# The 192 context rows in chunks of 128 and 64, with low and high parts of the 64 stacked in one tile

**Profiler page.** One profiled execution on the slowest core, in us unless ns is written; L12 is line 12 of the kernel. 1 busy time (PEld: TensorE's weight loads), 2 busy tenths in 40 slices (PEclk: granted clock), 3 DMA queues, 4 the chain that ended last, 5 costly groups with the idle time before them and its releaser, 6 DMA issues.

```text
span 768.0 us, 22695 instructions
## 1 busy us (share of the span) xinstructions
PE 711.1 (93%) x7218; PEld 597.3 (78%) x7219; DVE 595.5 (78%) x1431; ACT 448.3 (58%) x905; POOL 369.6 (48%) x337
## 2 busy tenths in 40 slices
PE   8798989898989897888999899998999999999995
PEld 6566776767676766787888788998998899989984
DVE  6787999889898988877578877767777677777763
ACT  3687889888888886777665343344433333333321
POOL 3586547878888887434336332231330433223323
PEclk9898999999999999988999999999999999999998
DMA  8653444645454545564336422454227423222313
GB/s 230 199 144 98 111 132 123 176 124 174 122 176 114 157 106 184 187 194 162 81 54 183 73 51 48 97 140 125 44 50 254 69 42 55 45 52 41 55 16 40
DMA packets 68720, 86.92 MB, mean 113 GB/s; under 512 B 7200, under 2 KB 61728, under 8 KB 68448
## 3 DMA queue, kind: packets, MB, share of 16 engines
q1 hardware_dynamic: 55120, 67.63, 30.4%
q0 software_dynamic: 13520, 18.23, 13.7%
HBM read 44.25 MB, written 29.00 MB: 95 GB/s over the span
## 4 chain that ended last, share of the span: by engine, by line
PE 52%; POOL 16%; DVE 10%; issue 9%; ACT 8%; DMA 2%; DVEq 1%; ACTq 0%; POOLq 0%; SPq 0%
PE psum L1051 47%; POOL expert_rows L728 4%; POOL stage L717 3%; PE psum L1134 2%; ACT arena L904 2%; PE psum L1178 1%; POOL arena L685 1%; DVE arena L1547 1%; PE psum L1074 1%; POOL arena L736 1%; ACT arena L922 1%; DVE late L1701 1%; DMA out<-v_y,y_idx 1%; DVE v_z L1672 1%; DVE neg_max L1647 1%
## 5 line engine op out<-in xcount | busy, mean ns | idle before, releaser
L980 ACT ACTIVATE late<-psum,b_s 128x256 f32<-128x256 f32 (+1 forms) x320 | 124.9, 450 | 139.3 <-PE psum L1051 139.2
L1051 PE MATMUL psum<-arena,late 128*128 x1728 | 194.6, 273 | 1.0 <-DVE late L1701 0.6
L1051 PE MATMUL psum<-v_z,w_hi 128*128 128x256 f16 (+1 forms) x1248 | 186.9, 262 | 4.2 <-DVE v_z L1681 3.9
L1051 PEld LDWEIGHTS psum<-arena,late 128*128 128x128 f16 x1728 | 168.7, 98 | 21.2 <-issue 1.8
L1051 PE MATMUL psum<-v_z,w_lo 128*128 128x256 f16 x496 | 135.5, 273 | 0.0
L1051 PEld LDWEIGHTS psum<-v_z,w_hi 128*128 x1248 | 116.6, 98 | 17.4 <-issue 6.0
L798 POOL DMA_INDIRECT acc_rows<-v_y,y_idx x36 | 58.0, 1611 | 132.9 <-DVE v_y L1727 108.7
L798 POOL DMA_INDIRECT out<-v_y,y_idx x34 | 54.1, 1591 | 125.6 <-DVE v_y L1727 85.2
L1701 DVE TENSOR_TENSOR late<-late 128x512 f16<-128x512 f32 x144 | 98.5, 692 | 6.2 <-ACT late L993 2.1
L904 ACT ACTIVATE arena<-psum,neg_max 128x512 f32<-128x512 f32 x128 | 88.2, 690 | 11.8 <-DVE neg_max L1647 11.8
L1647 DVE TENSOR_REDUCE neg_max<-psum 128x1 f32<-128x512 f32 x128 | 87.1, 681 | 10.1 <-PE psum L1051 9.0
(11 more groups left out here) (245 smaller groups left out, 1190.2 us busy)
## 6 DMA issues: line engine op xcount, KB each, us to landing
arena<-arena SPq DMA_DIRECT2D x96, 128.0 KB, 2.4
rows_r<-expert_rows SPq DMA_DIRECT2D x32, 260.0 KB
stage<-in_w1T SPq DMA_DIRECT2D x16, 512.0 KB, 5.9
arena<-in_x SPq DMA_DIRECT2D x8, 512.0 KB, 4.3
late<-in_x SPq DMA_DIRECT2D x8, 512.0 KB, 4.9
late<-in_w2T SPq DMA_DIRECT2D x8, 512.0 KB, 5.4
acc_rows<-late SPq DMA_DIRECT2D x8, 512.0 KB, 3.0
stage<-in_w2T SPq DMA_DIRECT2D x8, 512.0 KB, 5.2
```

Of the source, the lines that this page charges most:

```text
L980: last = act.activation(hid[:, m, cols], bank_h[m][:, cols], ACT.Gelu, bias=b1_s[:, bass.ds(e * HC + 2 * m + i, 1)], scale=1.0 / W_SCALE)
L1051: last = pe.matmul(dst, a, b_, start=start and i == 0, stop=stop and i == len(pairs) - 1)
```

**Old kernel.**

- median of 3 runs (lowest, highest): 768.72 us (767.2, 770.43)
- profiled execution, its span: 769.73 us, 768.0 us
- busy over the span: PE, DVE, ACT, POOL: 93%, 78%, 58%, 48%
- 160 to 220 us, busy of 60 us: PE, DVE, ACT, POOL: 55.24, 52.58, 51.42, 46.99 us
- 220 to 280 us, the same: 55.67, 53.42, 52.13, 50.53 us
- chain that ended last, 60 to 150 us, PE line 1051: 34.1%
- chain, 150 to 215 us, the largest shares: issue 22.1%, POOL L717 14.2%, POOL L728 12.1%
- chain from 15.12 us: q and v products of batch 0: 7.07 us, 36 products

**Task.**

```python
def reference(x, ctx_768, g_xattn, g_ffn, ...):      # x (8, 512, 256), ctx (8, 512, 192), float32
    q = layernorm(x) @ Wq.T                          # Wq (256, 256)
    k, v = ctx @ Wk.T, ctx @ Wv.T                    # Wk, Wv (256, 192)
    a = softmax(qh @ kh.T * 64 ** -0.5)              # per batch, 4 heads of 64, 512 keys
    x = x + tanh(g_xattn) * ((a @ vh) @ Wo.T + bo)
    z = layernorm(x)
    gates = top-2 of softmax(LN(z) @ router_w.T + router_b), normalised      # 8 experts
    expert_e(z) = gelu(LN_e(z) @ W1_e.T + b1_e) @ W2_e.T + b2_e              # hidden 1024
    return x + tanh(g_ffn) * sum_e gates_e * expert_e(z)
```

**Modification.** The chunks become 128 and 64 rows. The 64 rows are loaded twice, into partitions 0 to 63 and 64 to 127 of the second chunk, for the context and for the weights of k and v. The high part of the context is taken of all 128 partitions; then the low part of the first copy is written over its own high part in place, and the low part of the first chunk into a tile of its own. So the second chunk's context tile holds low parts below and high parts above: one product of 128 rows with the high weights gives low by high and high by high, and one of 64 rows with the low weights gives the third. A k or v tile takes three products and these two. Each context load becomes three transfers, and each of the loads of Wk and Wv too.

```diff
--- before.py
+++ after.py
@@ -44,7 +44,7 @@
     T = B * S
     NT_TOK = S // P
     DC = D // P
-    KVP = DKV // 2
+    KV2 = DKV - P
     HC = H // P
     NT = FULL_TILES + MIXED_TILES + PAIRS
     HALVES_AT = FULL_TILES + MIXED_TILES
@@ -56,11 +56,10 @@
     UNITS = NT_TOK * HEADS
     HDS = HD + 1
     QSCALE = float(HD) ** -0.5
-    assert D == 256 and S == 512 and HD == 64 and H == 1024 and UNITS == 16 and HEADS == 4
+    assert D == 256 and S == 512 and HD == 64 and H == 1024 and UNITS == 16 and HEADS == 4 and KV2 == P // 2
 
     x_v = x.rearrange("b (j p) d -> b p j d", p=P)
     out_v = out.rearrange("b s d -> (b s) d")
-    ctx_v = ctxT.rearrange("b (c p) s -> b p c s", p=KVP)
     w1_v = w1T.rearrange("e (c p) h -> (e c) p h", p=P)
     w2_v = w2T.rearrange("e (s c p) d -> (e s) p c d", p=P, s=2)
     rows_dram = nc.dram_tensor("expert_rows", (E * REGION + TILE, ROW), F32, kind="Internal").ap()
@@ -110,7 +109,7 @@
         x_in = take(NT_TOK * D * 4).rearrange("p (j d) -> p j d", j=NT_TOK)
         ctx_in = take(2 * S * 4).rearrange("p (c s) -> p c s", c=2)
         ctx_hi = take(2 * S * 2, F16).rearrange("p (c s) -> p c s", c=2)
-        ctx_lo = take(2 * S * 2, F16).rearrange("p (c s) -> p c s", c=2)
+        ctx_lo = take(2 * S * 2, F16).rearrange("p (c s) -> p c s", c=2)[:, 0, :]
         xT_hi = take(DC * S * 2, F16).rearrange("p (c s) -> p c s", c=DC)
         xT_lo = take(DC * S * 2, F16).rearrange("p (c s) -> p c s", c=DC)
         BEFORE_QK = used[0]
@@ -142,8 +141,8 @@
         stage = [sb(f"stage{i}", [P, H]) for i in range(2)]
         wqo = sb("wqo", [P, 4 * DC * D], F16)
         wq_hi, wq_lo, wo_hi, wo_lo = [wqo[:, i * DC * D:(i + 1) * DC * D].rearrange("p (c n) -> p c n", c=DC) for i in range(4)]
-        wk_hi, wk_lo = sb("wk_hi", [KVP, 2, D], F16), sb("wk_lo", [KVP, 2, D], F16)
-        wv_hi, wv_lo = sb("wv_hi", [KVP, 2, D], F16), sb("wv_lo", [KVP, 2, D], F16)
+        wk_hi, wk_lo = sb("wk_hi", [P, 2, D], F16), sb("wk_lo", [P, 2, D], F16)
+        wv_hi, wv_lo = sb("wv_hi", [P, 2, D], F16), sb("wv_lo", [P, 2, D], F16)
         z_next = [wqo[:, i * DC * TILE:(i + 1) * DC * TILE].rearrange("p (c n) -> p c n", c=DC) for i in range(2)]
         w2_stage = [stage[0][:, :], stage[1][:, :], late[:, 0:1024], late[:, 1024:2048]]
         w2_first = [late[:, 2048:3072], zr_stage]
@@ -443,7 +442,11 @@
         def proj_stage(name):
 
             at = 0 if name in "kq" else 2 * D
-            return (stage[1], KVP, slice(at, at + 2 * D)) if name in "kv" else (stage[0], P, slice(at, at + 2 * D))
+            return stage[1 if name in "kv" else 0], slice(at, at + 2 * D)
+
+        def stacked_parts(dst, src):
+
+            return [(dst[:, 0, :], src[0:P, :])] + [(dst[i * KV2:(i + 1) * KV2, 1, :], src[P:P + KV2, :]) for i in range(2)]
 
         def rows_sent_by(b):
 
@@ -456,11 +459,14 @@
         @block.sync
         def _(sp):
             sp.dma_start(x_in, x_v[0]).then_inc(x_loaded, 16)
-            sp.dma_start(ctx_in[0:KVP], ctx_v[0]).then_inc(ctx_loaded, 16)
+            for dst, src in stacked_parts(ctx_in, ctxT[0]):
+                sp.dma_start(dst, src).then_inc(ctx_loaded, 16)
 
             for name, w in (("k", WkT), ("q", WqT), ("v", WvT), ("o", WoT)):
-                buffer, rows, cols = proj_stage(name)
-                sp.dma_start(buffer[0:rows, cols].rearrange("p (c n) -> p c n", c=2), w.rearrange("(c p) n -> p c n", p=rows)).then_inc(proj_in[name], 16)
+                buffer, cols = proj_stage(name)
+                chunks = buffer[:, cols].rearrange("p (c n) -> p c n", c=2)
+                for dst, src in stacked_parts(chunks, w) if name in "kv" else [(chunks, w.rearrange("(c p) n -> p c n", p=P))]:
+                    sp.dma_start(dst, src).then_inc(proj_in[name], 16)
             sp.dma_start(gx[:, :], bc(g_xattn, P)).then_inc(small_in, 16)
             sp.dma_start(gf[:, :], bc(g_ffn, P)).then_inc(small_in, 16)
             sp.dma_start(tanh_bo[:, :], bc(bo, P)).then_inc(small_in, 16)
@@ -481,7 +487,8 @@
                     sp.wait_ge(ctx_hi_done, b + 1)
                     sp.wait_ge(ctx_lo_done, b + 1)
                     settle(sp)
-                    sp.dma_start(ctx_in[0:KVP], ctx_v[b + 1]).then_inc(ctx_loaded, 16)
+                    for dst, src in stacked_parts(ctx_in, ctxT[b + 1]):
+                        sp.dma_start(dst, src).then_inc(ctx_loaded, 16)
                 final = b == B - 1
                 for n in w1_pieces(b)[:2]:
                     load_w1(n)
@@ -682,7 +689,8 @@
 
             def ctx_low(b):
                 pool.wait_ge(ctx_hi_done, b + 1)
-                pool.tensor_tensor(ctx_lo[0:KVP], ctx_in[0:KVP], ctx_hi[0:KVP], ALU.subtract).then_inc(ctx_lo_done, 1)
+                pool.tensor_tensor(ctx_hi[0:KV2, 1, :], ctx_in[0:KV2, 1, :], ctx_hi[0:KV2, 1, :], ALU.subtract)
+                pool.tensor_tensor(ctx_lo, ctx_in[:, 0, :], ctx_hi[:, 0, :], ALU.subtract).then_inc(ctx_lo_done, 1)
 
             def residual(b):
 
@@ -825,11 +833,11 @@
         @block.scalar
         def _(act):
             def ctx_high(b):
-                act.wait_ge(ctx_loaded, 16 * (b + 1))
+                act.wait_ge(ctx_loaded, 48 * (b + 1))
 
                 if not (isinstance(b, int) and b == 0):
                     act.wait_ge(side_mm, (b - 1) * 16 if not isinstance(b, int) else max((b - 1) * 16, 8))
-                act.activation(ctx_hi[0:KVP], ctx_in[0:KVP], ACT.Copy).then_inc(ctx_hi_done, 1)
+                act.activation(ctx_hi[:, :, :], ctx_in[:, :, :], ACT.Copy).then_inc(ctx_hi_done, 1)
 
             def side(step, b, par):
 
@@ -1075,21 +1083,19 @@
                 elif kind in ("q", "k"):
                     if step.name == "k0":
                         pe.wait_ge(ctx_lo_done, b + 1)
+                    cols, pairs = slice(c * P, (c + 1) * P), []
                     if kind == "q":
-                        w, a, rows = (wq_hi, wq_lo), (xT_hi, xT_lo), P
+                        for k in range(2):
+                            pairs += three(wq_hi[:, k, cols], wq_lo[:, k, cols], xT_hi[:, k, :], xT_lo[:, k, :])
                     else:
-                        w, a, rows = (wk_hi, wk_lo), (ctx_hi, ctx_lo), KVP
-                    pairs = []
-                    for k in range(2):
-                        cols = slice(c * P, (c + 1) * P)
-                        pairs += three(w[0][:, k, cols], w[1][:, k, cols], a[0][0:rows, k, :], a[1][0:rows, k, :])
+                        pairs += three(wk_hi[:, 0, cols], wk_lo[:, 0, cols], ctx_hi[:, 0, :], ctx_lo)
+                        pairs += [(wk_hi[:, 1, cols], ctx_hi[:, 1, :]), (wk_lo[KV2:P, 1, cols], ctx_hi[KV2:P, 1, :])]
                     last = products(dst, pairs)
                 elif kind == "v":
                     for i in range(2):
                         toks = slice((2 * c + i) * P, (2 * c + i + 1) * P)
-                        pairs = []
-                        for k in range(2):
-                            pairs += three(ctx_hi[0:KVP, k, toks], ctx_lo[0:KVP, k, toks], wv_hi[:, k, :], wv_lo[:, k, :])
+                        pairs = three(ctx_hi[:, 0, toks], ctx_lo[:, toks], wv_hi[:, 0, :], wv_lo[:, 0, :])
+                        pairs += [(ctx_hi[:, 1, toks], wv_hi[:, 1, :]), (ctx_hi[KV2:P, 1, toks], wv_lo[KV2:P, 1, :])]
                         last = products(dst[:, i * D:(i + 1) * D], pairs)
                 elif kind == "out":
                     for i in range(2):
@@ -1356,17 +1362,18 @@
                 x_stats(0, j)
 
             def split_projection(name, hi, lo):
-                buffer, rows, cols = proj_stage(name)
+                buffer, cols = proj_stage(name)
                 i = "kqvo".index(name)
-                v.wait_ge(proj_in[name], 16)
-                v.tensor_scalar(hi[:, :, :].rearrange("p c n -> p (c n)"), buffer[0:rows, cols], W_SCALE, None, ALU.mult).then_inc(proj_hi, 1)
+                v.wait_ge(proj_in[name], 48 if name in "kv" else 16)
+                v.tensor_scalar(hi[:, :, :].rearrange("p c n -> p (c n)"), buffer[:, cols], W_SCALE, None, ALU.mult).then_inc(proj_hi, 1)
                 v.wait_ge(proj_hi, i + 1)
-                v.scalar_tensor_tensor(out=lo[:, :, :].rearrange("p c n -> p (c n)"), in0=buffer[0:rows, cols], scalar=W_SCALE,
+                v.scalar_tensor_tensor(out=lo[:, :, :].rearrange("p c n -> p (c n)"), in0=buffer[:, cols], scalar=W_SCALE,
                                        in1=hi[:, :, :].rearrange("p c n -> p (c n)"), op0=ALU.mult, op1=ALU.subtract).then_inc(proj_lo, 1)
 
             split_projection("k", wk_hi, wk_lo)
             v.wait_ge(ctx_hi_done, 1)
-            v.tensor_tensor(ctx_lo[0:KVP], ctx_in[0:KVP], ctx_hi[0:KVP], ALU.subtract).then_inc(ctx_lo_done, 1)
+            v.tensor_tensor(ctx_hi[0:KV2, 1, :], ctx_in[0:KV2, 1, :], ctx_hi[0:KV2, 1, :], ALU.subtract)
+            v.tensor_tensor(ctx_lo, ctx_in[:, 0, :], ctx_hi[:, 0, :], ALU.subtract).then_inc(ctx_lo_done, 1)
```

**Effect.** The edit cost 0.52% of the run time.

| | before | after |
|---|---|---|
| median of 20 runs each (lowest, highest) | 769.97 us (765.53, 772.08) | 773.62 us (768.92, 777.56) |
| ratio to before, 95% interval | | 1.0052 [1.0032, 1.0073] |
| profiled execution, its span | 769.73 us, 768.0 us | 777.47 us, 775.7 us |
| PE busy over the span | 711.1 us | 714.5 us |
| PE instructions | 7218 | 7170 |

The kernel became slower by 0.5%, about 4 us. The two profiled executions lie further apart than the medians: that of the changed kernel, 777.47 us, is 3.9 us above its median, that of before is at its median. The busy time of TensorE over a whole execution says little at this size: a kernel with the same products as before (its first loads cut, see the experiments) showed 706.3 us.

A forecast was written before the change was run, and what follows sets the result against it. TensorE was taken to bound only early batches and attention's end, a GpSimd loop the middle. A 2.5 us gain less 0.6 us GpSimd and about 1 us start gave about 1 us net: 768.7 to 767.7 us, range 763 to 771.5.

The forecast's parts named there:

- a batch loses two products of k and four of v: k and v steps: products saved at 0.22 us (k) and 0.11 us (v), 0.87 us a batch, 7.0 us over eight batches.
- TensorE does not set the pace of the middle batches: Attention, about 133 to 289 us: chain loops through GpSimd, period 38.8 us, no k or v step; saved 0.87 us becomes waiting.
- The gain on the path: Where TensorE is on the chain: one batch 0.87, two k steps 0.43, two v steps 0.44, start about 0.8: 2.5 us.
- The last term: Start of the kernel: v products saved, 4 of the 36 that took 7.07 us, about 0.8 us gained.
- GpSimd: 0.15 us a batch: GpSimd's context subtraction in the loop, 2.15 us, becomes two of 1.15 us: 0.15 us a batch, 0.6 us over four.
- The start: Start of the kernel: four transfers more are issued ahead of the weights of q, costing about 1 us.
- The way to the other side that was named: Extra transfers delay the first k step and placing of k and q by 2 us; doubled context loads delay w1: 771 us.

**Why the prediction was wrong.**

**The result.** 767.7 us was predicted (763 to 771.5), a gain of 1 us. The median was 773.62 us, ratio 1.0052 [1.0032, 1.0073]: slower, outside the range. The cause is the one product of 64 rows in each tile: it costs TensorE 0.2 us more than a product of 96 or 128 rows, where the product that the change removes had cost 0.22 us in a k tile and 0.11 us in a v tile.

**The step that failed: "a batch loses two products of k and four of v: 2 x 0.22 + 4 x 0.11 = 0.87 us".** A tile of k or v takes five products where it took six, and the prediction priced the five like the six of the old tile, 0.22 us (512 columns, k) and 0.11 us (256 columns, v) each, though one of them has 64 rows. In a k step the 64-row product is started 0.31 us after the one before and the next 0.32 us after it, against 0.22 between products of 96 or 128 rows; the loads of its weights and of those of the product behind start only with their own product, and not beneath the running one. Each such product costs 0.2 us more, six times a batch. A k step stayed at 1.28 us (before 1.30), and a v step grew from 1.32 to 1.50 us: 0.32 us a batch more.

**The main cause, shown from both sides.** With the last product of each tile taken over all 128 rows and everything else of the change kept, the kernel took 768.08 us, ratio to before 0.9969 [0.9954, 0.9984]: 6.4 us of the changed kernel's time hang on the 64-row products. With the kernel before left as it was and only its last product cut from 96 to 64 rows, which is less work, it took 775.06 us, ratio 1.0065 [1.0042, 1.0088]. With only the v tiles' last product widened it took 766.60 us, 0.9956 [0.9934, 0.9977]: with the k tiles left at 64 rows, all of the loss is gone, so the v tiles carry it.

**What held: TensorE does not set the pace of the middle batches.** The prediction said that from about 133 to 289 us a loop through GpSimd, 38.8 us long, turns a saving into waiting. TensorE's work in one such period differed by 1.85 us between four kernels (before, changed, changed with 128 rows throughout, before with 64-row products) and the period by 0.21. The margin on the other side is small: in the kernel before with 64-row products TensorE was busy for 36.71 of 38.84 us, and from 180 to 210 us the chain ran through TensorE.

**The gain on the path: 2.5 us was counted, and that this comes near what was measured is partly luck.** Outside that loop the prediction counted a batch, a pair of k steps, two v steps and the v products of the start. With 128 rows throughout, so that the five products are as dear as it assumed, the kernel was 0.31% faster than before, 2.4 us (interval 1.2 to 3.5), and that is after GpSimd's part: a net gain, where 1 us net was forecast. The last term was mis-sized: it took 4/36 of the 7.07 us of 12 q and 24 v products, 0.8 us, but the 24 v products began at 19.39 us and took about 2.6 us of it, so four of them are about 0.44 us and the sum is 2.2 us. In the changed kernel this term fell away: from 15.79 to 21.36 us its chain ran through the load of x, and not through these products.

**GpSimd: 0.15 us a batch was forecast.** The period grew by 0.20 us, of which the subtraction, split in two instructions, is 0.13.

**The start: about 1 us was forecast.** In the trace it looked like 2.2 us (ScalarE's copy of the second context at 33.34 us against 31.18). But the kernel before with its first loads cut into three was at a ratio of 1.0007 [0.9989, 1.0025], and the changed kernel with the load of x issued early at 1.0049 [1.0025, 1.0073], as without. A cost of the start is not seen in the time; one of up to 2 us is not excluded by the first of these intervals.

**The way to the other side that was named** (a delayed start and doubled context loads that hold back w1, 771 us) was the wrong one: both are kept in the kernel with 128 rows throughout, which is faster than before. The widths of the products were in the diff, and no k or v product of before had 64 rows.

**What stays open.** First, why widening the v tiles alone gives all of the gain. Second, where the 6.4 us between the medians of the changed kernel and of the one with 128 rows throughout arise. The profiled executions of these two are 10.3 us apart: 4.4 us had arisen by ScalarE's fifth context copy (150.05 against 145.66 us), about none in the loop, and 5.5 us from about 290 us to the first expert products (86.79 against 81.31 us). But in that last stretch the mean granted clock was 0.88 to 0.94 in the eight kernels, and two of them with the same products (before, and before with its first loads cut) differed there by 3.1 us, so one execution of each cannot say how much of the 5.5 us is the 64-row products.

**What to carry to other kernels.**

Price products by their rows as well as by their number: one product of 64 rows among products of 128 cost 0.2 us more than one of 128 rows here, nearly twice the 0.11 us of a whole 256-column product. Where the spare rows hold finite data whose product is harmless or, as here, adds a small term of the full sum (low by low), take all 128 rows. And before a saving on one engine is summed over the batches, find the loop that sets their period: here it ran through another engine, and a saving of TensorE there did not shorten it.

**What the runs showed of the hardware.**

A product of 64 rows behind one of 96 or 128 rows started 0.1 us late, and so did the one behind it (0.31 and 0.32 us after the start before, against 0.22, at 512 columns; 0.20 and 0.22 against 0.11 at 256). It was so at partitions 64 to 127 behind products of 128 rows, in the changed kernel, and at partitions 0 to 63 behind products of 96, in the kernel before with its last product cut to 64 rows. The weight loads of 0.09 us began together with their product there, and 0.21 us ahead of it between products of 128 rows at 512 columns. Products of 96 and of 128 rows followed each other with no such gap: 0.22 us.
